# Smaller work units at the end of a sparse graph-attention kernel, and each tile's logits to sums in one step

## The edit

Units become one of 8, eleven of 4, four of 2 and four of 1 tile. A unit of one tile loads its rows as two adjacent column pieces and has one shortlist of 24 keys per partition. Logits, exponents, weights and sums of a tile stand in one step (before: exponents and sums a step later), and its place follows from new constants. Indices are placed on VectorE ahead of the step's keys. The last tile is made and weighed in three portions of 4, 2 and 2 pairs, each with a semaphore for its gathers. The final checks over all tiles but the last stand ahead of the last tile's logits.

```diff
-UNIT_TILES = (8,) * 5 + (4,) * 4 + (2,) * 4
+UNIT_TILES = (8,) + (4,) * 11 + (2,) * 4 + (1,) * 4
-GATHER_STEPS = 0.8
+TABLE_STEPS = 9.0
+GATHER_STEPS = 0.82
+INDEX_LAG = 2.05
+ROWS_LAG = -0.2
+SUMS_LAG = 1.2
+LAST_CUTS = ((0, 4), (4, 6), (6, 8))
...
-    steps, free = [], 0.0
+    steps, summed, free = [], [], TABLE_STEPS
     for u in units:
-        ready = u.final + 2.6
-        for _ in range(u.n):
-            free = max(free, ready) + GATHER_STEPS
-            steps.append(int(free + 0.2))
-            if u.final == STEPS - 1:
-                steps[-1] = max(STEPS, steps[-1])
-    for t in range(2, len(steps)):
-        steps[t] = max(steps[t], steps[t - 2] + 1)
+        for t in range(u.tile0, u.tile0 + u.n):
+            free = max(free, u.final + INDEX_LAG, summed[t - RING] if t >= RING else 0.0) + GATHER_STEPS
+            step = math.ceil(free + ROWS_LAG)
+            if t >= 2:
+                step = max(step, steps[t - 2] + 1)
+            if u.final == STEPS - 1 or step >= STEPS:
+                step = max(step, STEPS, steps[t - 1] + 1)
+            steps.append(step)
+            summed.append(step + SUMS_LAG)
     return steps
...
# ScalarE
-                    if c == 0:
+                    if c == 1 and k < STEPS:
+                        for t in tiles(k):
+                            exponents(t)
                         for t in tiles(k - 1):
-                            exponents(t)
-                    if c == 1:
-                        for t in tiles(k - 2):
                             normalise(t)
-                    if c == 2:
-                        for t in tiles(k - 3):
+                    if c == 3 and k < STEPS:
+                        for t in tiles(k - 1):
                             store(t)
+                if k >= STEPS:
+                    for t in tiles(k - 1):
+                        normalise(t)
+                    for t in tiles(k - 1):
+                        store(t)
+                    for t in tiles(k):
+                        exponents(t)
...
# TensorE
+                if k - 1 in number and units[number[k - 1]].split > 1:
+                    merge(number[k - 1])
                 for c in range(CHUNKS):
...
-                    if c == 0 and k - 2 in number and number[k - 2] < len(units) - 1:
-                        turn_slots(number[k - 2])
-                    if c == 0 and k - 1 in number and units[number[k - 1]].split > 1:
-                        merge(number[k - 1])
-                    if c == 1:
-                        for t in tiles(k - 1):
+                    if c == 2:
+                        if k - 1 in number:
+                            turn_slots(number[k - 1])
+                        for t in tiles(k):
                             weigh(t)
-                if k == STEPS:
-                    turn_slots(len(units) - 1)
...
# VectorE
+            def tile_weights(k):
+
+                for t in tiles(k):
+                    if t < last_tile:
+                        make_logits(t, t + 1, 0, PAIRS)
+                for t in tiles(k):
+                    for n, lo, hi in cuts(t):
+                        if t == last_tile:
+                            make_logits(t, n, lo, hi)
+                        make_weights(t, n, lo, hi)
...
-                for t in tiles(k):
-                    make_logits(t)
+                if k < STEPS:
+                    tile_weights(k)
+                    for t in tiles(k - 1):
+                        finish(t)
+                else:
+                    for t in tiles(k - 1):
+                        finish(t)
+                    if last_tile in tiles(k):
+                        check_all(setup)
+                    tile_weights(k)
+                if k < STEPS and k - 1 in number:
+                    place_unit(number[k - 1], listing)
+                    if number[k - 1] == 0:
+                        begin_tiles()
                 if k < HEAD:
...
                     take_top(k, unit_of_step[k])
...
-                if k - 1 in number and number[k - 1] < len(units) - 1:
-                    place_unit(number[k - 1], listing)
-                    if number[k - 1] == 0:
-                        begin_tiles()
-                for t in tiles(k - 2):
-                    finish(t)
-                for t in tiles(k - 1):
+                for t in tiles(k):
                     invert(t)
-                for t in tiles(k):
-                    make_weights(t)
+                if last_tile in tiles(k):
+                    check_last(setup)
```

More of the change, by code:

```diff
@@ L1 @@
+import math
 import numpy as np
@@ L23 @@
 SHORT = 32
+SHORT_ALONE = 24
 PAIRS = 8
@@ L71, in chunk @@
     def chunk(self, j, c):
+        if self.n == 1:
+            return self.tile0, self.columns(0, 2 * c), 2 * c
         per_part = CHUNKS // self.split
@@ L131, in gat_kernel, with shortlists_of, short, shortlists_to @@
         tiles_at.setdefault(k, []).append(t)
-    last_step = step_of[-1] + 4
+    last_tile, last_step = TILES - 1, step_of[-1] + 1
     def tiles(k):
         return tiles_at.get(k, [])
+    def shortlists_of(u):
+        return max(1, u.n // 2)
+    def short(u):
+        return SHORT if u.n > 1 else SHORT_ALONE
+    def shortlists_to(i):
+        return sum(shortlists_of(v) for v in units[:i + 1])
+    def cuts(t):
+        if t < last_tile:
+            return [(t + 1, 0, PAIRS)]
+        return [(t + 1 + n, lo, hi) for n, (lo, hi) in enumerate(LAST_CUTS)]
     with ctx:
@@ L155, in gat_kernel @@
         shortlists = sb("shortlists", [P, OCTET // 2, SHORT])
-        remaining = sb("remaining", [P, OCTET // 2 * SHORT])
+        remaining = sb("remaining", [P, OCTET * SHORT_ALONE])
         slots = sb("slots", [P, SLOTS])
@@ L187, in gat_kernel @@
         column = sb("column", [P, PIECE], BF16)
-        column_lhs = sb("column_lhs", [P, OCTET + 4 + 2, P], BF16)
+        column_lhs = sb("column_lhs", [P, OCTET + 4 + 2 + 1, P], BF16)
         powers = sb("powers", [P, BITS])
@@ L235, in gat_kernel @@
         rows_in = [sem(f"rows_in{i}") for i in range(RING)]
+        last_rows_in = [sem(f"last_rows_in{i}") for i in range(len(LAST_CUTS))]
         apart_ready = sem("apart_ready")
@@ L300, in gat_kernel @@
         adj_v = adj.rearrange("(b p) (o c) -> o p b c", p=P, c=PIECE)
+        adj_alone = adj.rearrange("(b p) (o t c) -> b o p t c", p=P, t=2, c=PIECE)
         x_block = x.rearrange("(m i p) f -> m p i f", i=BLOCK * BATCH, p=P)
@@ L422, in _ @@
                         sp.wait_ge(signs_done, n - ADJ_RING + 1)
-                    sp.dma_start(adj_sb[:, n % ADJ_RING, :, :], adj_v[col // PIECE][:, row_block:row_block + 2, :])\
-                        .then_inc(adj_in[n % ADJ_RING], 16)
+                    if u.n > 1:
+                        taken = adj_v[col // PIECE][:, row_block:row_block + 2, :]
+                    else:
+                        taken = adj_alone[row_block][col // (2 * PIECE)]
+                    sp.dma_start(adj_sb[:, n % ADJ_RING, :, :], taken).then_inc(adj_in[n % ADJ_RING], 16)
             sp.wait_ge(flag_ready, 1)
@@ L450, in _ @@
             pool.wait_ge(attend_ready, 1)
-            for i, u in enumerate(units):
-                pool.wait_ge(index_ready, i + 1)
+            for n, u in enumerate(units):
+                pool.wait_ge(index_ready, n + 1)
                 for t in range(u.tile0, u.tile0 + u.n):
@@ L456, in _ @@
                         pool.wait_ge(pv_done, t - RING + 1)
[L457 to L461, removed]
+                    for i, (_, lo, hi) in enumerate(cuts(t)):
+                        landed = rows_in[t % RING] if t < last_tile else last_rows_in[i]
+                        for q in range(lo, hi):
+                            pool.indirect_dma_start(
+                                out=gathered[:, t % RING, q, 0:ROW], out_offset=None, in_=table,
+                                in_offset=bass.IndirectOffsetOnAxis(ap=index[:, t * PAIRS + q:t * PAIRS + q + 1], axis=0),
+                                bounds_check=N - 1, oob_is_err=False).then_inc(landed, 16)
             pool.wait_ge(checks_ready, 1)
@@ L500, in exponents @@
             def exponents(t):
-                act.wait_ge(logits_ready, t + 1)
-                nc.scalar.activation(exps[:, t % 2, :], logits[:, t % 2, :], ACT.Exp, bias=zero_col[:, :])\
-                    .then_inc(exps_ready, 1)
+                for n, lo, hi in cuts(t):
+                    cols = slice(lo * BITS, hi * BITS)
+                    act.wait_ge(logits_ready, n)
+                    nc.scalar.activation(exps[:, t % 2, cols], logits[:, t % 2, cols], ACT.Exp, bias=zero_col[:, :])\
+                        .then_inc(exps_ready, 1)
             def normalise(t):
@@ L572, in number_columns @@
                     pe.wait_ge(keys_taken, k - 1)
-                kind = {8: 0, 4: OCTET, 2: OCTET + 4}[u.n] + k - u.first
+                kind = {8: 0, 4: OCTET, 2: OCTET + 4, 1: OCTET + 6}[u.n] + k - u.first
```

(133 more changed lines are left out.)

## What the kernel has to compute

```python
def reference(x, adj, W1, b1, a1, a2, b2):   # x 8192x256 f32, adj 8192x8192 int32
    inp = jnp.maximum(_layernorm(x, axis=-1), 0.0)
    h = inp @ W1 + b1
    e = jax.nn.leaky_relu((h @ a1)[:, None] + (h @ a2)[None, :] + b2, 0.2)
    attention = jnp.where(adj > 0, e, jnp.float32(-1000000000000.0))
    attention = jax.nn.softmax(attention, axis=1)
    return x + jax.nn.elu(attention @ h)
```

## The kernel as it stood

| what | value |
|---|---|
| time, median of 3 runs | 938.62 us (938.55 to 942.16) |
| profiled execution, its own time | 938.7 us |
| its span | 936.9 us |
| PE / DVE / ACT / POOL busy | 73% / 55% / 64% / 58% of the span |
| mean rate of the DMA | 360 GB/s |
| share of the chain that ended last: DMA / PE / ACT / issue | 46% / 14% / 11% / 10% |

### Its profile

How to read it: one execution, slowest core, us unless ns; L and a number is a source line. 1 busy time by engine, 2 the same in 40 slices (tenths; PEclk the granted TensorE clock), 3 DMA queues, 4 the chain that set the end, 5 groups by cost and what they waited for, 6 DMA issues and landing times.

```text
span 936.9 us, 10284 instructions
## 1 busy us (share of the span) xinstructions
PE 683.1 (73%) x2654; PEld 404.3 (43%) x2654; DVE 511.3 (55%) x2272; ACT 601.0 (64%) x498; POOL 547.8 (58%) x557
## 2 busy tenths in 40 slices
PE   1688778667777777687777787769686876867674
PEld 0456555134543444244443544235353543534363
DVE  8676676531474346524473247463654556576652
ACT  0566566776677677767776677667676776667411
POOL 2111111277737772777447771777777777777772
PEclk9999999779888797777996799698897898889877
DMA  8899999999999999999999999999999999999421
GB/s 297 309 351 358 356 366 359 389 390 391 389 400 395 390 392 400 397 390 392 395 395 392 390 379 403 394 391 379 392 392 391 388 384 391 383 380 390 149 73 48
DMA packets 115338, 337.11 MB, mean 360 GB/s; under 512 B 16438, under 2 KB 37498, under 8 KB 115280
## 3 DMA queue, kind: packets, MB, share of 16 engines
q1 hardware_dynamic: 78928, 277.50, 78.4%
q0 software_dynamic: 27136, 50.57, 15.3%
q10 hardware_dynamic: 9216, 8.39, 2.6%
HBM read 344.85 MB, written 16.81 MB: 386 GB/s over the span
## 4 chain that ended last, share of the span: by engine, by line
DMA 46%; PE 14%; ACT 11%; issue 10%; DVE 9%; POOL 8%; ACTq 0%; SPq 0%; POOLq 0%; DVEq 0%
DMA adj_sb<-adj 45%; ACT signs L475 10%; POOL gathered L458 8%; PE ps L628 8%; PE ps L588 4%; DMA gathered<-table,index 2%; DVE winners L764 1%; PE ps L565 1%; DVE stats L676 1%; DVE remaining L774 1%; DVE exp_out L863 1%; DVE gathered L704 1%; ACT exp_out L511 0%; DVE shortlists L771 0%; ACTq L516 0%
## 5 line engine op out<-in xcount | busy, mean ns | idle before, releaser
L458 POOL DMA_INDIRECT gathered<-table,index x512 | 516.9, 1010 | 232.3 <-issue 151.2
L475 ACT ACTIVATE signs<-adj_sb,below 128x2048 bf16<-128x2048 int32 x256 | 509.8, 2000 | 191.9 <-DMA adj_sb<-adj 188.9
L588 PE MATMUL ps<-signs,scaled 128*128 128x512 bf16 (+2 forms) x1024 | 289.2, 423 | 176.0 <-ACT signs L475 175.5
L628 PE MATMUL ps<-gathered,weights 128*128 128x258 f32 x1024 | 286.2, 442 | 21.2 <-DVE weights L846 13.9
L628 PEld LDWEIGHTS ps<-gathered,weights 128*128 128x128 f32 x1024 | 229.2, 227 | 87.4 <-DVE weights L846 32.2
L588 PEld LDWEIGHTS ps<-signs,scaled 128*128 128x128 bf16 (+2 forms) x1024 | 93.1, 106 | 333.4 <-ACT signs L475 240.7
L764 DVE MAX8 winners<-ps 128x8 f32<-128x128 f32 x512 | 107.5, 281 | 180.8 <-PE ps L588 180.6
L446 POOL DMA_DIRECT2D table<-gathered x32 | 23.5, 735 | 117.1 <-DVE s_cols L708 117.1
L827 DVE TENSOR_TENSOR logits<-s_spread,gathered 128x64 f32<-128x64 f32 x64 | 14.2, 222 | 140.7 <-DMA gathered<-table,index 140.3
L565 PE MATMUL ps<-w_ext,gathered 128*128 128x258 f32 x256 | 64.2, 394 | 1.3 <-DVE s_cols L708 1.0
L510 ACT ACTIVATE relu_out<-ps,recip 128x256 f32<-128x256 f32 x64 | 29.8, 465 | 44.9 <-DVE recip L856 44.9
(11 more groups left out here) (96 smaller groups left out, 387.4 us busy)
## 6 DMA issues: line engine op xcount, KB each, us to landing
adj_sb<-adj SPq DMA_DIRECT2D x256, 1024.0 KB, 14.2
table<-gathered POOLq DMA_DIRECT2D x32, 257.0 KB, 8.0
x_sb<-x SPq DMA_DIRECT2D x16, 512.0 KB, 13.1
gathered<-table,index POOLq DMA_INDIRECT x512, 5.7
out<-result ACTq DMA_DIRECT2D x64, 128.0 KB, 6.4
w_ext<-L_gnn_W SPq DMA_DIRECT2D x1, 256.0 KB, 3.9
bound<-L_gnn_a SPq DMA_DIRECT2D x2, 128.0 KB, 6.5
w_ext<-L_gnn_b SPq DMA_DIRECT2D x1, 128.0 KB, 4.5
```

The costliest lines, as they stand in the source:

```text
L458: pool.indirect_dma_start(out=gathered[:, t % RING, q, 0:ROW], out_offset=None, in_=table, in_offset=bass.IndirectOffsetOnAxis(ap=index[:, ...
L475: nc.scalar.activation(signs[:, n % SIGN_RING, :, :], adj_sb[:, n % ADJ_RING, :, :], ACT.Sign, bias=below[:, :]).then_inc(signs_done, 1)
L588: last = nc.tensor.matmul(sums[k % 2][rows, cols], scaled[:, at, 0:u.groups], signs[:, n % SIGN_RING, t, cols], start=False, stop=(at == u ...
L628: last = nc.tensor.matmul(out_ps[q], weights[:, q, i, :], gathered[:, t % RING, i, :], start=(i == 0), stop=(i == PAIRS - 1))
```

## Expected

The prediction took transfers to bound the body, so only the tail could win: indices at 895.2 us plus tail terms gave 936.9, plus 3.5 stream delay a span of 940.4, time 941 us, range 931 to 950.

## On the chip

The kernel now needs 27.1% more time.

| what | before | after |
|---|---|---|
| time, median | 938.59 us (935.18 to 942.16, 4 runs) | 1192.8 us (1190.17 to 1195.12, 4 runs) |
| span of the profiled execution | 936.9 us | 1191.3 us |
| last signs of the matrix start at | 879.2 us | 1127.5 us |
| from there to the end of the span | 57.7 us | 63.8 us |

The ratio is 1.2708 (95% interval 1.2674 to 1.2742): the change makes the kernel 27% slower. Of the 254.4 us between the spans, 248.3 lie ahead of the last signs and 6.1 behind them. So nearly all of the loss is in the stream, not in the tail that the prediction added up.

What follows compares the result with a forecast made beforehand.

Steps and rivals of the forecast that it cites:

- the tail that the prediction added up: From last matrix chunk to end: indices at 895.2 us, then tile finishes, checks, portions, matmuls and end, reaching 936.9 us.
- the first sentence of the argument: Kernel body, 600 to 820 us: bound by its transfers, DMA share 1.03 at 388 GB/s.
- the tail's terms: Behind indices at 895.2: 0.9 finish, 27 three tiles, 1.6 checks, 4.4 portions, 1.5 matmuls, 2.1 + 0.3 + 3.9 to the end.
- two delayed gathers: Stream's end: about two tiles of gathers, 1.05 MB and 2.7 us each, move ahead of it; 5.4 us at most.
- The strongest way to slower: All three weighings at the low clock's 6.17 us (cycle 10.6) and both gathered tiles delaying the stream in full: 948 us.
- Three tiles one after another: Behind the last indices: each tile costs weighing, finish and logits to weighing, 7.5 to 10.6 us, taken 9.0; 27 for three.
- from the last indices to the end: Tail behind the last indices, from 895.2 to 936.9 us: forecast 41.7 us.
- the last indices came 20.2 us after the last signs' start: Last signs' start to last indices: forecast 16.0 us, indices at 895.2 through a shorter shortlist, wider list, no weights between.
- The last unit's rows: Last unit, now one tile: its gathered rows could land about 11 us earlier.
- the delay of the stream: Stream ends later because about two tiles of gathers move ahead of its end: 3.5 us taken, 5.4 at most.

## Looking back

### Why the prediction was wrong

**The cause.** The kernel took 1192.8 us in place of 938.6 because the change closes a long circle of waits through three engines in every step. In a step ScalarE turns four chunks of the matrix into signs, TensorE packs them, and VectorE takes keys from the packed sums and, at the end of a unit, lists row indices; beside it VectorE makes a tile's logits, ScalarE its exponents, and TensorE weighs its gathered rows. A tile's exponents now stand ahead of the third and fourth chunks' signs of its step. Its logits stand behind the keys and the list of the step before. Those keys need the fourth chunk's packs, and these stand behind that step's weighing, which needs that step's exponents. Each engine works in the order of its program: ScalarE stood 488.9 us at exponents, though chunks lay ready behind them (for all chunks together it waited 21.2 us). The Trainium skill states such an order for ScalarE and VectorE ("strict FIFO") and for TensorE's matmuls (PSUM — Partial Sum Buffer, Engine vs sequencer instructions). The trace agrees: ScalarE sat idle for those 488.9 us, with signs that could have been made next in its program.

One turn took 12.9 to 15.3 us in a plain step and 20.1 to 21.7 in a step with a list, 16.2 on the mean of eight, where the stream of before takes 12.9 us per step. So the long turns make most of the loss, and the plain ones, being no shorter than the stream's step, never make it good. Before, exponents came one step after the logits and ScalarE waited 29.4 us for logits in total. A tile's weights stood ahead of the list there, so that TensorE weighed (888.37 to 894.83 us in the last step) while VectorE listed (from 888.48).

**What shows it.** Moving nothing but the exponents and the normalising behind the fourth chunk's signs brought the ratio to the kernel before from 1.271 to 1.072. Moving nothing but the weighing behind the fourth chunk's packs brought it to 1.197. Both together gave 1.031 and restored the stream's rate (389 GB/s from 600 to 820 us, before 388, after the change 314). With the tile's order of before, and units, merge and placing of the indices as changed, the kernel took 943.9 us, ratio 1.005.

**The step that failed.** It was the first sentence of the argument: the body is bound by its transfers, the change leaves their bytes alone, and so only the tail counts. The bytes did stay (337.1 MB both times) and the DMA share was full before, but a full share says only that the order of before gives the DMA enough to do. It does not say that a new order will. The new order was read for the last four steps alone, where the same line-up of finish, logits and weights was found to run one tile after another; the same reading was not made for the middle of the kernel, where ScalarE also has signs behind the exponents. The durations for it were in the trace of the kernel before: weighing 3.7 to 6.2 us, keys 1.7, signs 2.0, packs 1.9 and 1.0, logits 0.8, exponents and normalising 1.2. Around the circle that is 12.3 to 14.8 us for a plain step, and a shortlist (2.5) and a list (5.5) come on top, against 12.9 us per step.

**The range.** 931 to 950 us was the range of the tail's terms and of two delayed gathers only. The strongest way to slower was priced at 948 us from a low TensorE clock and these gathers. A stalled stream was not among the ways, so nothing in the range could hold it.

**The tail: sized rightly behind the last indices, not ahead of them.** Three tiles one after another were forecast at 9.0 us each and took 9.3 (1149.27 to 1158.57) and 9.25; from the last indices to the end 41.7 us were forecast and 43.5 measured. But the last indices came 20.2 us after the last signs' start, where 16.0 were forecast: the same fault in small, a tile's weighing of 5.4 us ahead of the last packs. The last unit's rows did come early (its last gather was issued 10 us behind the indices, before 22), and the gain was lost to tiles 60 to 63 standing in a row: from the last signs to the end it took 63.8 us, before 57.7.

**Smaller units alone: gain and delay cancel.** The new units alone, in the order of before, gave a ratio of 0.998 (0.9965 to 1.0003). There the end came 8.4 us sooner after the last signs (49.3 us in place of 57.7), and the last signs started 8.0 us later (887.2 in place of 879.2). The prediction had the delay of the stream, but at 3.5 us with 5.4 as its most, from the bytes of two gathered tiles at 1.05 MB each. Bytes explain it even less than that: the queue of the gathers moved 50.57 MB, of which 8.4 are the table's stores, which leaves 0.66 MB per tile. What makes it 8.0 us was not isolated. In the changed order small units make the kernel slower, because each list lengthens a turn of the circle: with the units of before the ratio was 1.203 in place of 1.271. The last four steps, each with a list, show it most; there one tile's exponents follow another's after 25.5 us (1123.78 to 1149.27).

### What to carry to other kernels

When work of one item is pulled into a single step of a loop that several engines run in fixed order, follow one item around all engines until the circle closes and add its links, for the plain step and for the longest one. If the sum exceeds the step's budget, the transfers starve, however idle each engine looks; and if the plain step has no room either, the long ones are never made good. A wait for a slow chain belongs one step later (ratio 1.005 here); behind the work that feeds the stream of the same step it did less (1.072, and 1.031 with the weighing moved too). A busy DMA in the profile before is a property of the order, and has to be argued again for a new order.

### What the runs showed of the hardware

With the stream starved, a 1 MB chunk landed 8.5 us after its issue (median) where it took 14.2 before, and a 128 KB store 1.8 us in place of 6.4. The differences, 5.7 and 4.6 us, go with the fuller queues of before; how much of the rest is queueing too no run shows.

The same matmul of a weighing (128x258 f32) took either about 0.38 or 0.80 us, so sixteen took 3.7 to 6.5 us in both kernels. The slow ones became more: the mean of one rose from 442 to 475 ns while the mean granted clock fell from 0.87 to 0.79, with TensorE busy 62% of the span in place of 73%. So TensorE's own work became slower in a kernel that gave it less to do per microsecond, and that lengthens a link of the circle. It doesn't simply follow from a starved stream: with the weighing moved behind the fourth chunk's packs the rate was 335 GB/s from 600 to 820 us, and the mean of one matmul 422 ns.
